# A Mamba layer whose gate, projections and softplus steps are placed one step later, with one wait moved to the head of the next task's front

## The chip, the cores and the metric

The kernel runs on one core of one Trainium2 chip. A core has TensorE (PE), VectorE (DVE), ScalarE (ACT), GpSimd (POOL) and SyncE (SP), each with its own queue of instructions, which meet only at semaphores. The metric is the device time of one execution in microseconds (us); lower is better.

## The reference

Four layers in a row work on `x` of shape (2, 64, 256, 256), each of the form `x = x + layer(groupnorm(x))`: an attention-like 3x3 layer, a Mamba layer, a gated layer with an 8x8 FFT filter, and an 8x8 DCT with rounding. The change lies in the Mamba layer alone, which runs two Mamba blocks with a layer norm after each over the 65,536 positions of each of the 2 batch elements:

```python
xr = x @ in_w.T
u, res = (xr[..., :d_in], xr[..., d_in:])        # d_in = 128
u = _silu(causal_conv4(u) + conv_b)
xdbl = u @ xproj_w.T
delta = softplus(xdbl[..., :dt_rank] @ dt_w.T + dt_b)
Bm, Cm = ...                                      # 16 states each, from xdbl
h = exp(delta * A) * h + delta * Bm * u           # along the positions
y = sum over states of h * Cm, + u * D
y = (y * _silu(res)) @ out_w.T                    # then layer norm
```

## The kernel before

Only `mamba_layer` matters here. It cuts the positions into `NK` = 64 chunks of T = 1024. A task is one chunk of one block (`l` = 0 or 1) of one batch element (`b`), so there are 256 tasks; they run one after another, the second block one chunk behind the first. The loop body ("turn") holds four tasks, and each engine runs the same `main(t, before, after, done)` for every task: `t` is the task that is scanned now, `before` the one whose back part (gate, output projection, norm) is finished meanwhile, `after` the one whose front part (projections, delta) is made ready.

A task has N = 16 states, numbered n = 0 to 15, in Q = 4 groups of four; a tile of [128, 1024] holds 32 channels times 4 states, so four tiles `j` hold the 128 channels. For each n:

- ACT makes `da` = exp(delta * A) from the broadcast `d_bc` (`decay`, L1174), in the order `DECAYS`: 0 to 7, 12, 13, 8, 14, 9, 10, 15, 11. For n = 8 to 11 the result goes to a PSUM tile `px`.
- DVE makes the product `px` = B * `du_bc` (L1303, "product n") and scans it (L1309, "scan n"). For n = 8 to 11 POOL has made the product (`xs`, L1349), and DVE only scans.
- POOL multiplies `h` with the broadcast C (L1357, "product n of POOL"), and PE sums four of them into `py` (`add_y`, L1016). PE spreads the rows of B into `px` (`spread_b`, L1002) for states 0, 4 and 12.

The front of task `after`, in its order of dependence: PE `front_u` (L973) into the PSUM tile `pm`; ACT `front_silu`: table load, two Silus into `u` (L1092), later two into the gate `sr` (L1098), table load back; PE `front_res` (L981) into `pm` between them; PE `front_bc` (`pm` <- `u`, `w_bc`, L944), ACT `front_bc` copies it to `cf` (L1106); PE `front_dt` (`pm` <- `u`, `w_dt`), then ACT Abs and Relu (`front_abs`, L1117 and L1118), Exp (`front_exp`, L1122), Ln (`front_ln`, L1126); POOL `front_dl` adds `delta` (L1324) and `front_du` multiplies `du` (L1331). SP then broadcasts: `spread_c(t, 3)`, four `d_bc` (L895), `b_bc` between them, four `du_bc` (L901) with `c_bc` 0 between the first and the second.

`skip` on PE (`py` <- `u`, `w_skip`) opens the sum `py` of task `t`; it waits for DVE's gate of the task before, which reads `py`. The gate (L1276) multiplies `py` with `sr` and signals `yg_done`. `u` and `sr` have two buffers each, taken by the parity of the task.

Where the parts of `before` and `after` stand among the 16 steps is written by hand, in `GATE_AT`, `STATS_AT`, `OUT_AT`, `DL_AT`, `DU_AT`, `ZN_AT` (after which n on DVE or POOL) and in the order of calls in `main` of PE and ACT. SP waits in `spread_c` for POOL's product 4q - 5 of the task, ahead of everything queued behind it, and in `spread_du` for DVE's product 12 + j. A task counts its signals with `nth`: `t.nth()` is the number of tasks up to and with `t`, so `after.nth() - 2` is that of `before`.

Of the kernel before, what the change touches and what calls it, by code (L numbers as in the profile page):

```python
# [682 lines left out]
def mamba_layer(nc, dram, bn1, bn2, L, T):  # L683
# [12 lines left out]
    with ctx:  # L696
# [3 lines left out]
        def sem(name):  # L700
            return ctx.enter_context(nc.semaphore(name))
# [84 lines left out]
        yg_done = sem("y_gated")  # L786
# [4 lines left out]
        du_done = sem("du_ready")  # L791
# [1 line left out]
        gnorm = GroupNorm(nc, ctx, "l1", bn1, pair, pm)  # L793
        block = ctx.enter_context(nc.Block())

        GATE_AT, STATS_AT = 2, 6
        OUT_AT, DL_AT, DU_AT, ZN_AT = 0, 6, 7, 13
        POOL_X_AT = {0: 0, 2: 1, 3: 2, 5: 3}

        DECAYS = (0, 1, 2, 3, 4, 5, 6, 7, 12, 13, 8, 14, 9, 10, 15, 11)  # L800
# [139 lines left out]
        def _(pe):  # L940
            def halves(out, w, rhs, start=True, stop=True):
                for i in range(2):
                    cut = slice(i * HALF, (i + 1) * HALF)
                    last = nc.tensor.matmul(out[:, cut], w, rhs[:, cut], start=start, stop=stop)  # L944
                return last
# [15 lines left out]
            def front_u(t, now):  # L961
                if t.l == 0:
                    pe.wait_ge(hx_done[t.b], t.k + 1)
                else:
                    pe.wait_ge(hy_done, t.k * 4 + 2 * t.b + 2)
                if now and now.from_(2):
                    pe.wait_ge(rs_done, now.nth(0, 2) - 4)
                elif now:
                    pe.wait_ge(soft, now.nth(1, 4))
                for i in range(2):  # L970
                    for m in range(2):
                        at = 2 - 2 * m + i * HALF
                        last = nc.tensor.matmul(pm[:, i * HALF:(i + 1) * HALF], w_tap[t.l][:, m, :],  # L973
                                                tile_of(t)[:, at:at + HALF], start=(m == 0), stop=(m == 1))
                    last.then_inc(u_ps, 1)
# [8 lines left out]
            def front_bc(t):  # L984
                pe.wait_ge(sr_done, t.nth(1, 2))
                halves(pm[64 * t.par:64 * t.par + 64, :], w_bc[t.l][:, :], u[t.par]).then_inc(proj_ps, 1)

            def front_dt(t):
                pe.wait_ge(cf_done, t.nth())
                halves(pm, w_dt[t.l][:, :], u[t.par]).then_inc(proj_ps, 1)  # L990
# [20 lines left out]
            def add_y(t, q):  # L1011
                pe.wait_ge(m2_done, t.nth(4 * q + 3, N))
                for i in range(2):
                    cut = slice(i * HALF, (i + 1) * HALF)
                    for j in range(J):
                        last = nc.tensor.matmul(py[32 * j:32 * j + 32, cut], ysel[:, :], h[:, (4 * q + j) % 8, cut],  # L1016
                                                start=False, stop=(q == Q - 1))
                last.then_inc(y_sum, 1)
# [9 lines left out]
            def back_var(t):  # L1028
                pe.wait_ge(zc_done, t.nth(1, 2))
                halves(pm, ones64, sq).then_inc(var_ps, 1)  # L1030

            def main(t, before, after, done):
                if after:
                    front_u(after, t)
                if before:
                    add_y(before, 3)
                spread_b(t, 1)
                if after:
                    front_res(after)
                    front_bc(after)  # L1040
                skip(t)
                if after:
                    front_dt(after)
                add_y(t, 0)
                if before:
                    back_z(before, t, after)
                add_y(t, 1)
                spread_b(t, 3)
                if before:
                    back_var(before)  # L1050
                add_y(t, 2)
                if after:
                    spread_b(after, 0)
# [12 lines left out]
        def _(act):  # L1066
# [18 lines left out]

            def front_silu(t):
                if t.from_(2):
                    act.wait_ge(du_done, t.nth() - 2)
                for i in range(2):
                    cut = slice(i * HALF, (i + 1) * HALF)  # L1090
                    act.wait_ge(u_ps, t.nth(i, 2))
                    nc.scalar.activation(u[t.par][:, cut], pm[:, cut], ACT.Silu, bias=conv_b[t.l]).then_inc(u_done, 1)  # L1092
                for i in range(2):
                    cut = slice(i * HALF, (i + 1) * HALF)
                    act.wait_ge(res_ps, t.nth(i, 2))
                    if i == 0 and t.from_(2):
                        act.wait_ge(yg_done, t.nth() - 2)
                    nc.scalar.activation(sr[t.par][:, cut], pm[:, cut], ACT.Silu).then_inc(sr_done, 1)  # L1098
                act.preload_act_table_set("natural_log_exp_and_others")

            def front_bc(t):
                act.wait_ge(proj_ps, t.nth(0, 2))
                if t.from_(2):
                    act.wait_ge(c_out, 16 * (t.nth() - 2))
                rows = slice(64 * t.par, 64 * t.par + 64)
                nc.scalar.activation(cf[rows, :], pm[rows, :], ACT.Copy).then_inc(cf_done, 1)  # L1106
# [6 lines left out]
            def front_abs(t):  # L1113
                act.wait_ge(proj_ps, t.nth(1, 2))
                if t.from_(1):
                    act.wait_ge(du_done, t.nth() - 1)
                nc.scalar.activation(sp[:, :], pm[:, :], ACT.Abs, bias=dt_b[t.l]).then_inc(soft, 1)  # L1117
                nc.scalar.activation(delta[:, :], pm[:, :], ACT.Relu, bias=dt_b[t.l]).then_inc(soft, 1)  # L1118

            def front_exp(t):  # L1120
                act.wait_ge(soft, t.nth(0, 4))
                nc.scalar.activation(sp[:, :], sp[:, :], ACT.Exp, scale=-1.0).then_inc(soft, 1)  # L1122

            def front_ln(t):
                act.wait_ge(soft, t.nth(2, 4))
                nc.scalar.activation(sp[:, :], sp[:, :], ACT.Ln, bias=one_c[:, :]).then_inc(soft, 1)  # L1126
# [34 lines left out]
            def decay(t, n):  # L1161
                if n < J:
                    act.wait_ge(d_in[n], 16 * t.nth())
                if n in POOL_X:
                    out = px[(t.par + n) % 2]
                    act.wait_ge(scanned, t.nth(n - 2, N))
                else:
                    out = da_of(t, n)
                    at = TILED.index(n) - 4
                    if at >= 0:  # L1170
                        act.wait_ge(scanned, t.nth(TILED[at], N))
                    elif t.from_(1):
                        act.wait_ge(scanned, t.nth(TILED[at], N) - N)
                nc.scalar.activation(out[:, :], d_bc[:, n % J, :], ACT.Exp,  # L1174
                                     scale=a_neg[t.l][:, n:n + 1]).then_inc(da_done, 1)
# [6 lines left out]
            def main(t, before, after, done):  # L1182
                if not isinstance(t.turn, int) and t.c == -2:
                    act.preload_act_table_set("natural_log_exp_and_others")
                decay(t, 3)
                if after and after.l == 0:
                    norm_hx(after)
                decay(t, 4)
                if before:
                    keep_state(before, 3)  # L1190
                decay(t, 5)
                decay(t, 6)
                if after:
                    front_silu(after)
                decay(t, 7)
                if after:
                    front_bc(after)
                decay(t, 12)
                keep_state(t, 0)
                if after:  # L1200
                    front_abs(after)
                decay(t, 13)
                if after:
                    front_exp(after)
                decay(t, 8)
                if after:
                    front_ln(after)
                decay(t, 14)
                decay(t, 9)
                decay(t, 10)  # L1210
                decay(t, 15)
                decay(t, 11)
                if before:
                    back_z(before)
                keep_state(t, 1)
                if before:
                    back_ln(before)
                    back_rstd(before)
                for n in range(3):
                    if after:  # L1220
                        decay(after, n)
                    if n == 0:
                        keep_state(t, 2)
                if before:
                    back_norm(before)
# [1110 lines left out]
```

## Time and profile before

| | before |
|---|---|
| median of 3 runs | 20746.32 us (20743.88 to 20749.07) |
| the profiled execution's own time | 20746.32 us |
| its span in the profile | 20744.5 us |
| busy, share of the span | PE 66%, DVE 87%, ACT 55%, POOL 86% |
| granted TensorE clock, mean | 0.749 |
| Mamba layer | the middle of the span; in 3000 to 15000 us: DVE 90%, POOL 91%, ACT 59%, PE 63% busy, granted clock 0.69, 16 DMA engines 50% |

Busy time is the time in which an engine worked on an instruction; "issue" is idle time in which the engine waited for nothing that the profile shows. A bracket behind a row of the timeline gives the idle time ahead of it and what ended it. The granted clock is the TensorE clock as a share of 2.4 GHz; here it is 0.50 or 1.00.

### The profile page before, as it was taken

The page shows a single profiled execution, that of the slowest core. Times are in us where ns is not written, and L with a number is a line of the kernel's source. Part 1 is how long each engine was busy: PE and PEld are TensorE (multiplying, and loading weights), DVE is VectorE, ACT ScalarE, POOL GpSimd, SP SyncE. Part 2 cuts the span into 40 slices and gives each one's busy share as a digit, 9 for nine tenths or more (in the row PEclk, how much of TensorE's full clock was granted, in tenths as well). Part 3 has the DMA queues.
Part 4 walks back from the last instruction along what each step waited for, and adds up shares of the span by engine and source line. Part 5 has one row for each costly group of instructions (what it writes and reads, how often), then busy time and mean ns, then how long its engine had stood idle before and what let it go on. Part 6 is the DMA issues. An engine that isn't in the chain of part 4 may idle for free. (4 is left out here: it accounts for less than half of the span.)

```text
span 20744.5 us, 181970 instructions
## 1 busy us (share of the span) xinstructions
PE 13763.5 (66%) x46050; PEld 4919.7 (24%) x46050; DVE 18101.0 (87%) x11642; ACT 11422.1 (55%) x12716; POOL 17752.5 (86%) x7608
## 2 busy tenths in 40 slices
PE   4885666666666666666666666666666668888885
PEld 2331111111111111111111111111111124444444
DVE  5778889888998989988899989999899978888896
ACT  1115555555555555555555555555555546666663
POOL 3778999999999999998999999999999968888891
PEclk8886666766666666666666667776666679999997
DMA  3224554455455545544554455455544521111113
GB/s 118 94 89 122 128 127 123 125 128 128 124 125 129 126 122 130 128 125 122 128 129 124 125 129 128 125 126 128 129 123 125 127 59 30 30 30 30 30 26 134
DMA packets 615783, 2243.08 MB, mean 108 GB/s; under 512 B 74881, under 2 KB 92147, under 8 KB 591091
## 3 DMA queue, kind: packets, MB, share of 16 engines
q1 hardware_dynamic: 610146, 2232.63, 41.7%
q10 hardware_dynamic: 5265, 7.14, 0.1%
q14 instruction: 339, 2.78, 0.0%
q8 instruction: 33, 0.54, 0.0%
HBM read 990.77 MB, written 174.96 MB: 56 GB/s over the span
## 5 line engine op out<-in xcount | busy, mean ns | idle before, releaser
L1357 POOL TENSOR_TENSOR h<-h,c_bc 128x1024 f32<-128x1024 f32 x4096 | 9574.8, 2356 | 879.5 <-DVE h L1309 866.9
L1309 DVE TENSOR_TENSOR_SCAN h<-da,state,px 128x1024 f32<-128x1024 f32 x3072 | 7210.1, 2347 | 398.5 <-DVE px L1303 159.6
L1174 ACT ACTIVATE da<-d_bc,a_neg 128x1024 f32<-128x1024 f32 x3072 | 3523.6, 1147 | 3134.3 <-DVE h L1309 3108.8
L1016 PE MATMUL py<-h,ysel 128*32 128x512 f32 x16384 | 2724.6, 797 | 2730.7 <-POOL h L1357 2730.7
L1303 DVE TENSOR_TENSOR px<-px,du_bc 128x1024 f32<-128x1024 f32 x3072 | 3783.5, 1232 | 823.8 <-issue 308.9
L1946 POOL TENSOR_TENSOR acc<-acc,ta 128x1024 f32<-128x1024 f32 (+1 forms) x1040 | 2426.4, 2341 | 484.6 <-DVE acc L1846 360.8
L1309 DVE TENSOR_TENSOR_SCAN h<-px,state,xs 128x1024 f32<-128x1024 f32 x1024 | 2349.2, 2336 | 309.2 <-ACT px L1174 307.1
L1002 PE MATMUL px<-cf,bsel 32*128 32x512 f32 x3072 | 1363.2, 978 | 1689.0 <-DVE h L1309 1689.0
L1349 POOL TENSOR_TENSOR xs<-du_bc,b_bc 128x1024 f32<-128x1024 f32 x1024 | 2417.0, 2360 | 0.0
L1846 DVE SCALAR_TENSOR_TENSOR p_c<-zb,w_dw,p_c 128x1024 f32<-128x1024 f32 (+1 forms) x1560 | 1986.9, 1274 | 43.7 <-PE p_c L1618 11.4
L1016 PEld LDWEIGHTS py<-h,ysel 128*32 128x32 f32 x16384 | 502.0, 129 | 4528.0 <-POOL h L1357 3369.2
L1745 ACT ACTIVATE ta<-zb,w_dw 128x1024 f32<-128x1024 f32 (+1 forms) x1040 | 1170.0, 1130 | 312.6 <-POOL acc L1946 291.0
L1601 PE MATMUL p_i<-basis,v 128*128 128x128 f32 x6144 | 970.0, 295 | 382.6 <-ACT zb L1724 372.2
L1174 ACT ACTIVATE px<-d_bc,a_neg 128x1024 f32<-128x1024 f32 x1024 | 1122.6, 1112 | 83.6 <-DVE h L1309 81.9
L678 POOL TENSOR_TENSOR apr<-apr 128x1024 f32<-128x1024 f32 x325 | 824.4, 2545 | 389.9 <-DVE apr L657 384.5
L1618 PE MATMUL p_c<-zb,diag 128*128 128x512 f32 x2064 | 1006.9, 622 | 166.1 <-DVE acc L1846 131.3
L973 PE MATMUL pm<-hx,w_tap 128*128 128x512 f32 x1024 | 732.3, 880 | 542.0 <-ACT hx L1082 542.0
L1324 POOL TENSOR_TENSOR delta<-delta,sp 128x1024 f32<-128x1024 f32 x256 | 600.7, 2346 | 541.8 <-ACT sp L1126 541.8
L944 PE MATMUL pm<-u,w_bc 128*64 128x512 f32 x1024 | 925.1, 1059 | 176.0 <-ACT sr L1098 176.0
L1135 ACT ACTIVATE yg<-pm,eps_c 128x1024 f32<-128x1024 f32 x256 | 285.3, 1115 | 1303.5 <-PE pm L944 1303.5
L1002 PEld LDWEIGHTS px<-cf,bsel 32*128 32x128 f32 x3072 | 333.6, 265 | 2762.3 <-DVE h L1309 2333.2
L1601 PEld LDWEIGHTS p_i<-basis,v 128*128 128x128 f32 x6144 | 784.4, 194 | 814.1 <-ACT zb L1724 558.0
(222 smaller groups left out, 20673.4 us busy)
## 6 DMA issues: line engine op xcount, KB each, us to landing
d_bc<-delta SPq DMA_DIRECT2D x1024, 512.0 KB, 8.4
du_bc<-du SPq DMA_DIRECT2D x1024, 512.0 KB, 8.7
c_bc<-c_rows_dram SPq DMA_DIRECT2D x1024, 512.0 KB, 5.6
b_bc<-c_rows_dram SPq DMA_DIRECT2D x256, 512.0 KB, 8.0
hx<-x_dram SPq DMA_DIRECT2D x252, 256.5 KB, 6.1
st_x<-in_x_dram SPq DMA_DIRECT2D x32, 1024.0 KB, 4.9
ax<-in_x_dram SPq DMA_DIRECT2D x64, 512.0 KB, 3.4
xr<-x_dram SPq DMA_DIRECT2D x64, 512.0 KB, 5.8
```

The source lines that it names most:

```text
L1002: last = nc.tensor.matmul(px[(t.par + q // 3 + q) % 2][:, cut], bsel[rows, q, :], cf[rows, cut], start=True, stop=True)
L1016: last = nc.tensor.matmul(py[32 * j:32 * j + 32, cut], ysel[:, :], h[:, (4 * q + j) % 8, cut], start=False, stop=(q == Q - 1))
L1174: nc.scalar.activation(out[:, :], d_bc[:, n % J, :], ACT.Exp, scale=a_neg[t.l][:, n:n + 1]).then_inc(da_done, 1)
L1303: nc.vector.tensor_tensor(out=x[:, :], in0=b[:, :], in1=du_bc[:, j, :], op=ALU.mult).then_inc(m1_done, 1)
L1309: nc.vector.tensor_tensor_scan(h[:, n % 8, PAD:T + PAD], a[:, :], x[:, :], state[:, 2 * t.l + t.b, n:n + 1], ALU.mult, ALU.add).then_inc(s ...
L1349: nc.gpsimd.tensor_tensor(out=xs[i][:, :], in0=du_bc[:, n % J, :], in1=b_bc[:, :], op=ALU.mult).then_inc(xs_done, 1)
L1357: nc.gpsimd.tensor_tensor(out=h[:, n % 8, 0:T], in0=h[:, n % 8, PAD:T + PAD], in1=c_bc[q % 2][:, :], op=ALU.mult).then_inc(m2_done, 1)
L1601: last = nc.tensor.matmul(p_i[:, c], v[j // 2 % 2][:, j % 2, c], basis[:, 1, :], start=True, stop=True)
L1618: last = nc.tensor.matmul(p_c[odd(s, u)][:, i * 512:i * 512 + rows * W], diag[:, oc, t, :], zb[b][:, oc, y:y + rows, dx:dx + W], start=(t ...
L1745: nc.scalar.activation(ta[odd(s, u)][t][:, 0:n * W].rearrange("p (y x) -> p y x", y=n), zb[b][:, oc, y:y + n, dx:dx + W], ACT.Identity, sc ...
L1846: nc.vector.scalar_tensor_tensor(out=out, in0=zb[b][:, oc, y:y + n, dx:dx + W], scalar=w_dw[:, oc, m:m + 1], in1=other, op0=ALU.mult, op1= ...
L1946: nc.gpsimd.tensor_tensor(out=acc[h][oc][:, c], in0=acc[h][oc][:, c], in1=ta[o][t][:, c], op=ALU.add).then_inc(added, 1)
```

## The change

Five edits, all in `mamba_layer`:

- DVE: the gate of the task before goes from behind scan 2 to behind scan 3 (`GATE_AT`).
- POOL: `delta` and `du` of the next task go one product later each (`DL_AT`, `DU_AT`).
- PE: the order `res`, `bc`, `skip`, `dt`, `add_y(t, 0)` becomes `res`, `skip`, `bc`, `add_y(t, 0)`, `dt`.
- ACT, `front_silu`: the wait for `du_done` at its head becomes the wait for `yg_done`, which stood ahead of the first half of `sr`.
- ACT, `main`: `cf`, Abs with Relu, Exp and Ln of the next task are placed later among the decays: `cf` behind decay 12 and `keep_state`, Abs and Relu behind decay 13, Exp behind decay 8, Ln behind decays 14 and 9.

```diff
-        GATE_AT, STATS_AT = 2, 6
-        OUT_AT, DL_AT, DU_AT, ZN_AT = 0, 6, 7, 13
+        GATE_AT, STATS_AT = 3, 6
+        OUT_AT, DL_AT, DU_AT, ZN_AT = 0, 7, 8, 13
...
                 if after:
                     front_res(after)
-                    front_bc(after)
                 skip(t)
                 if after:
+                    front_bc(after)
+                add_y(t, 0)
+                if after:
                     front_dt(after)
-                add_y(t, 0)
                 if before:
                     back_z(before, t, after)
...
             def front_silu(t):
                 if t.from_(2):
-                    act.wait_ge(du_done, t.nth() - 2)
+                    act.wait_ge(yg_done, t.nth() - 2)
...
                     act.wait_ge(res_ps, t.nth(i, 2))
-                    if i == 0 and t.from_(2):
-                        act.wait_ge(yg_done, t.nth() - 2)
...
                 decay(t, 7)
-                if after:
-                    front_bc(after)
                 decay(t, 12)
                 keep_state(t, 0)
                 if after:
-                    front_abs(after)
+                    front_bc(after)
                 decay(t, 13)
                 if after:
-                    front_exp(after)
+                    front_abs(after)
                 decay(t, 8)
                 if after:
-                    front_ln(after)
+                    front_exp(after)
                 decay(t, 14)
                 decay(t, 9)
+                if after:
+                    front_ln(after)
                 decay(t, 10)
```

## Rows read from the trace of the kernel before

**Rows 1.** Windows: us, then busy time of PE, PEld, DVE, ACT, POOL; clock, DMA share, GB/s.
```profile
3000.00:15000.00 12000.00, 7576.99 (x21856) 2137.38 (x21856) 10810.97 (x5973) 7072.63 (x7643) 10922.41 (x4707) 0.69 0.50 126
```

**Rows 2.** Groups by line of DVE, 3000 to 15000 us: busy, mean ns, idle before.
```profile
L1303 DVE TENSOR_TENSOR px<-px,du_bc 128x1024 f32<-128x1024 f32 x2429 | 2991.5, 1232 | 622.3 <-issue 248.9 <-PE px L1002 214.3 <-DMA du_bc<-du 36.6
L1309 DVE TENSOR_TENSOR_SCAN h<-px,state,xs 128x1024 f32<-128x1024 f32 x809 | 1856.2, 2336 | 240.4 <-ACT px L1174 238.4
```

**Rows 3.** Timeline of DVE in one task: start, duration, instruction, idle before.
```profile
6913.64 1.20 DVE L1276 TENSOR_TENSOR yg<-py,sr 128x1024 f32<-128x1024 f32 x1
6914.76 1.22 DVE L1303 TENSOR_TENSOR px<-px,du_bc 128x1024 f32<-128x1024 f32 x1
6916.10 2.35 DVE L1309 TENSOR_TENSOR_SCAN h<-da,state,px 128x1024 f32<-128x1024 f32 x1
...
6931.22 2.35 DVE L1309 TENSOR_TENSOR_SCAN h<-da,state,px 128x1024 f32<-128x1024 f32 x1
6934.80 2.35 DVE L1309 TENSOR_TENSOR_SCAN h<-px,state,xs 128x1024 f32<-128x1024 f32 x1 [1.23 <-ACT px L1174]
6937.91 6.84 DVE L1309 TENSOR_TENSOR_SCAN h<-px,state,xs 128x1024 f32<-128x1024 f32 x3 [0.76 <-ACT px L1174]
6945.34 1.23 DVE L1303 TENSOR_TENSOR px<-px,du_bc 128x1024 f32<-128x1024 f32 x1 [0.60 <-PE px L1002]
...
6957.83 2.35 DVE L1309 TENSOR_TENSOR_SCAN h<-da,state,px 128x1024 f32<-128x1024 f32 x1
6964.64 1.23 DVE L1303 TENSOR_TENSOR px<-px,du_bc 128x1024 f32<-128x1024 f32 x1 [4.46 <-issue]
```

**Rows 4.** Timeline of ACT in the same task.
```profile
6914.93 1.28 ACT L1092 ACT_TABLE_LOAD   x1
6916.22 1.27 ACT L1092 ACTIVATE u<-pm,cols 128x512 f32<-128x512 f32 x2
...
6920.78 0.60 ACT L1098 ACTIVATE sr<-pm 128x512 f32<-128x512 f32 x1 [1.11 <-PE pm L981]
...
6925.14 1.02 ACT L1106 ACTIVATE cf<-pm 64x1024 f32<-64x1024 f32 x1 [1.30 <-PE pm L944]
...
6933.65 1.11 ACT L1174 ACTIVATE px<-d_bc,a_neg 128x1024 f32<-128x1024 f32 x1
6934.69 1.14 ACT L1126 ACTIVATE sp<-sp,one_c 128x1024 f32<-128x1024 f32 x1
```

**Rows 5.** Timeline of PE in the same task.
```profile
6916.96 3.78 PE L981 MATMUL pm<-hx,w_res 64*128 64x512 f32 x4 [2.06 <-ACT u L1092]
6921.43 3.68 PE L944 MATMUL pm<-u,w_bc 128*64 128x512 f32 x4 [0.69 <-ACT sr L1098]
6925.03 2.87 PE L944 MATMUL py<-u,w_skip 128*128 128x512 f32 x4
6927.74 1.88 PE L944 MATMUL pm<-u,w_dt 128*128 128x512 f32 x4
6929.55 1.92 PE L1016 MATMUL py<-h,ysel 128*32 128x512 f32 x16
...
6940.61 3.54 PE L1016 MATMUL py<-h,ysel 128*32 128x512 f32 x16 [6.79 <-POOL h L1357]
```

**Rows 6.** Timeline of POOL in the same task.
```profile
6935.91 2.35 POOL L1324 TENSOR_TENSOR delta<-delta,sp 128x1024 f32<-128x1024 f32 x1 [2.69 <-ACT sp L1126]
```

**Rows 7.** SP's queue in the same task, and the landing times of tile `du_bc`.
```profile
6941.27 5.65 SPq L895 DMA_DIRECT2D d_bc<-delta  x3
...
6951.66 0.54 SPq L901 DMA_DIRECT2D du_bc<-du  x1
...
DMA to landing us min/median/max: 6.7/8.7/13.8
```

**Rows 8.** Windows during PE's `bc` and `dt` (columns as in rows 1).
```profile
6921.40:6925.00 3.60, 3.57 (x4) 0.75 (x4) 3.44 (x3) 2.43 (x2) 3.60 (x2) 0.50 0.36 146
6926.90:6929.60 2.70, 2.70 (x11) 0.99 (x13) 2.58 (x2) 0.40 (x2) 2.70 (x2) 1.00 0.22 49
```

## The prediction

> **What bounds the kernel now.** I read the windows first, to find the layer and its rate, then the groups by line, then the timeline of one task engine by engine, and last the queue of transfers. The change touches only the Mamba layer, 256 tasks of 1024 positions. Over 12,000 us of it VectorE (DVE) is busy 90%, GpSimd (POOL) 91%, ScalarE (ACT) 59% and TensorE (PE) 63% [rows 1]. DVE's products (L1303) occur 2429 times there, twelve to a task [rows 2]: 202.4 tasks, 59.3 us each. Neither DVE nor POOL is full: what counts is who waits for whom. DVE's two groups show it [rows 2]: per task, 238.4/202.4 = 1.18 us wait for an ACT decay (scans 8 and 9), 214.3/202.4 = 1.06 us for TensorE's spread of B (the product of step 12), 248.9/202.4 = 1.23 us of "issue" (mostly the loop's edge), 0.18 us for a `du_bc` transfer.
>
> I follow one task, with times as us after 6900. DVE gates the task before at 13.64 to 14.84, runs scan 3 from 16.10, scan 7 from 31.22 to 33.57, waits 1.23 and runs scan 8 at 34.80, scans 9 to 11 from 37.91 to 44.75, product 12 at 45.34, scan 15 from 57.83 to 60.18 [rows 3]. Meanwhile ACT and PE make the front of the next task, and POOL and the transfers carry it on:
>
> - ACT: table load 14.93, `u` 16.22, second half of the gate `sr` 20.78 to 21.38, `cf` 25.14, decay 8 33.65, the logarithm 34.69 to 35.83 [rows 4].
> - PE: `res` 16.96 to 20.74, `bc` 21.43 to 25.11, `skip` 25.03, `dt` 27.74 to 29.62, `add_y(0)` 29.55 (1.92 us), `add_y(1)` 40.61, after 6.79 us of waiting for POOL's product 7 [rows 5].
> - POOL adds `delta` from 35.91 to 38.26 after 2.69 us of waiting for the logarithm [rows 6]. SP issues the `d_bc` transfers from 41.27, `du_bc` 0 at 51.66; a landing takes 8.7 us in the median [rows 7], so `du_bc` 0 is there at 60.36, just when scan 15 ends (60.18).
>
> So two chains meet at the end of a task: DVE's own row of scans, and the front chain table load, `u`, `res`, `bc`, `cf`, `dt`, logarithm, `delta`, broadcasts. Only at the loop's edge (every fourth task) does DVE start later, 64.64, after 4.46 us of "issue" [rows 3].
>
> **The change, part by part.**
>
> 1. *The gate goes behind scan 3, and `u` waits for it.* In the old code ACT's first Silu waits for `du_done` of two tasks back, long past; the wait for the gate stands at `sr`. In the new code ACT stops at the very head of the front for `yg_done` at `after.nth() - 2`, which is the gate of the task `before`, and that gate now comes one product and scan later. Scan 3 begins 1.12 us earlier without the gate ahead of it (13.64 to product 3 at 14.76), ends at 16.10 + 2.35 - 1.12 = 17.33, and the gate ends at 18.44 (it starts some 0.1 before the scan's end, as at 13.64). ACT was free at 14.93. Its queue is in order: behind the wait stand the table load, both Silus, decays 7 and 12, `cf` and all of the front. Load and `u` follow: 18.44 + 0.09 + 1.29 = 19.82 instead of 16.22: 3.6 us later. For DVE alone the gate's move costs nothing: the same instruction between other scans.
>
> The Silu is the first activation that needs the other table, and the row shows its load starting only as decay 6 ends, with `u` 0.01 us behind it [rows 4]. I take the load to stay behind the new wait. The Trainium skill (ScalarE: Activation LUTs, "Table sets: the hidden batching unit") says that the compiler puts a load before an activation that needs one; placed between wait and activation that gives my 3.6 us, placed ahead of the wait 2.3 us.
>
> 2. *PE's order.* `res` starts 3.6 later, 20.56 to 24.34. `skip` now fills the hole until `sr` is done (21.38 + 3.6 = 24.98), but it is longer than the hole, and `bc` waits for it. In the trace PE's granted clock was 0.50 (1.2 GHz) through `bc` and 1.00 (2.4 GHz) in `dt` [rows 8]; it rose after the four pieces of `res`, the four of `bc` and two of `skip`. With the order changed these ten are `res`, `skip` and half of `bc`: `skip` takes 3.6 at the low clock (25.03 - 21.43, what `bc` takes from start to start), `bc` 2 x 0.92 + 2 x 0.47 = 2.8 us (quarters of `bc` and of `dt`). So `bc` ends at 24.26 + 3.6 + 2.8 = 30.66, against 25.11. The Trainium skill (TensorE: Matmul & The Clock Gate, Part 1) has the clock rise once the array is kept busy; since `res`, `skip` and `bc` now follow without a hole, it could rise earlier, and I price that below as a rival.
>
> 3. *ACT's order.* Load, decay 7, decay 12 and `keep_state` end by 24.98 + 3.6 = 28.6, before `bc`; putting them ahead of `cf` costs nothing. `cf` runs 30.7 to 31.7, decay 13 hides behind. `add_y(0)` (1.92) runs 30.6 to 32.5 while `cf` runs, and delays `dt` by 0.8: `dt` 32.5 to 34.4. Before, four activations (Abs, Relu, decay 13, Exp) stood between `dt`'s end at 29.62 and decay 8 at 33.65, 4.03 us, so 1.01 each. Now there are two: decay 8 at 34.4 + 2.05 = 36.45, done 37.55. Scan 8 starts at 37.6 instead of 34.80: 2.8 us late. Exp, decay 14 and decay 9 follow (39.5 to 40.6), so scan 9 starts at 40.65 instead of 37.91; scans 10 and 11 run behind it to 40.65 + 6.84 = 47.5.
>
> 4. *POOL's order.* Product 7 now runs right after scan 7 (33.6 to 36) instead of behind `delta`. So `add_y(1)` is over long before scan 10 ends, and PE spreads B during scan 11: product 12's wait, 0.60 here and 1.06 in the mean, shrinks to about 0.1. Product 12 starts at 47.6 against 45.34: DVE's own row is 2.25 us longer here; with the mean waits (1.18 + 1.06 before, 4.0 + 0.7 + 0.1 after) 2.6. I take 2.4. The logarithm, now behind decays 14 and 9, ends at 41.7, not 35.83. `delta` ends at 44.1, product 8 and `du` behind it at 48.8, before SP wants it.
>
> 5. *Transfers.* `c_bc` 3 waits for product 7 and no longer holds SP back, so the first `d_bc` goes at 44.2 against 41.27: 2.9 later. The queue behind it is the same (51.66 - 41.27 = 10.39), so `du_bc` 0 is issued at 54.6 and lands at 63.3 against 60.36: 2.9 later. POOL has ten instructions from 44.1 at some 2.3 each, until 67.2, as the next scan 0 ends (63.3 + 3.7, as from product 3 to the end of scan 3): no third bound.
>
> Sum: the three tasks within a turn are bound by `du_bc`, 192 x 2.9 = 557; the one at the loop's edge, where the transfer has landed, by DVE's row, 64 x 2.4 = 154. Together 711 us on the profiled 20746.3 (its span is 20744.5; it is also the median of the runs), 21,457; I say 21,450, +3.4%. The pipeline's first and last tasks are costed like the others. Bounds of the open prices: the load ahead of the wait gives 1.3 us less a task (21,120); both `skip` and `bc` wholly at 1.2 GHz give 0.9 us more (21,680).
>
> **Rivals.**
>
> A. *The clock rises before `skip`.* Then `skip` and `bc` take 1.9 each, `bc` ends at 28.2, `cf` starts at 28.6, `dt` ends at 32.1, the first `d_bc` goes some 0.6 us later than now: 256 x 0.6 = 150, 20,900. For it: no hole behind `res`. Against it: 0.69 us was the only hole before, and the clock stayed low across it.
>
> B. *The wait for the gate costs nothing* (the change does not do what I read in it). In the old code `sr` waits for the same gate, and it was PE that it was seen waiting for. Were `u` at 16.22 still, decay 8 would end at 34.55 (against 34.76) and product 12 lose its 1.06 us; but the logarithm would end at 38.8 and `d_bc` go at 41.2, as now, so within a turn the transfer gives nothing. Only the loop's edge gains 1.2: 64 x 1.2 = 77, 20,670, and 20,440 if landings are quick enough for all 256. It decides if ACT gets past the wait by 14.9; against it stand 3.5 us between that and the gate's end.
>
> C. *Everything cancels*: load ahead of the wait and an early clock together bring `d_bc` to 41.3, no change, 20,750.
>
> **How the numbers follow.** The forecast has 0.76 (a fifth of it with the early load, near 21,120), A 0.09, B 0.08, C 0.04; 0.03 is for a longer time than all of these. The likeliest gives 21,450. From 21,050 to 21,730 leaves out A, B, C and a little on top, about 2 in 10. A run of this kernel tells 0.2% (41 us) from no change; slower than that are the forecast, A and the rest, 0.88; same 0.04; faster 0.08.
>
> **What would show it.** ACT idle 3.5 us ahead of the Silu table load, released by DVE's gate L1276, in every task. PE's `skip` right behind `res`, `bc` ending nearly 16 us after decay 6. DVE waiting about 4 us for ACT ahead of scan 8, and hardly for PE ahead of product 12. POOL idle over 5 us ahead of `delta`. A task of about 61.9 us. I am wrong if the idle ahead of the table load is missing, if PE's clock is high in `skip`, or if DVE catches up between product 12 and the next task because landings are shorter than 8.7 us.

## The result, and the profile after

The change made the kernel slower: 21261.6 us in the median (21254.4 to 21276.5, 4 runs) against 20747.7 (20743.9 to 20751.3, 4 runs) beside it, a ratio of 1.0249 with a 95% interval of 1.0231 to 1.0267. The profiled execution has a span of 21257.5 us, 513 more than before. The forecast was 21,450, its range 21,050 to 21,730.

In the rows after the change most lines of the Mamba layer have a number one lower: the scan is L1308, the product L1302, the gate L1275. First the page's busy times, then the window that answers to [rows 1] and VectorE's groups that answer to [rows 2].

```profile
PE 13465.4 (63%) x46050; PEld 4898.2 (23%) x46050; DVE 18104.5 (85%) x11642; ACT 11369.7 (53%) x12716; POOL 17731.2 (83%) x7608
```

```profile
3000.00:15000.00 12000.00, 7099.07 (x21093) 2049.83 (x21094) 10436.93 (x5763) 6782.04 (x7372) 10529.03 (x4544) 0.72 0.50 122
```

```profile
L1308 DVE TENSOR_TENSOR_SCAN h<-px,state,xs 128x1024 f32<-128x1024 f32 x782 | 1795.1, 2337 | 805.2 <-ACT px L1173 805.2
L1302 DVE TENSOR_TENSOR px<-px,du_bc 128x1024 f32<-128x1024 f32 x2344 | 2886.1, 1231 | 442.6 <-issue 225.8 <-DMA du_bc<-du 112.0 <-DVE h L1308 7.5
```

DVE does the same work (18,104 us against 18,101) and every engine is busy for a smaller share: the time went into waits. 2344/12 = 195.3 tasks fit into the 12,000 us, 61.4 us each, against 59.3. Per task the wait of scans 8 and 9 for ScalarE's decays went from 1.18 us to 805.2/195.3 = 4.12; product 12's wait for TensorE, 1.06 before, is gone from the row; the wait for `du_bc` went from 0.18 to 0.57. That is 2.94 - 1.06 + 0.39 = 2.3 us more, and "issue" gives 0.07 back: 2.2, against the 2.1 by which a task is longer.

One task of the changed kernel, where DVE's gate is at 20.12 (us after 6900; it answers to 13.64 in [rows 3]). DVE:

```profile
6917.86 2.35 DVE L1308 TENSOR_TENSOR_SCAN h<-da,state,px 128x1024 f32<-128x1024 f32 x1
6920.12 1.20 DVE L1275 TENSOR_TENSOR yg<-py,sr 128x1024 f32<-128x1024 f32 x1
...
6939.95 2.35 DVE L1308 TENSOR_TENSOR_SCAN h<-px,state,xs 128x1024 f32<-128x1024 f32 x1 [3.71 <-ACT px L1173]
6942.97 6.83 DVE L1308 TENSOR_TENSOR_SCAN h<-px,state,xs 128x1024 f32<-128x1024 f32 x3 [0.67 <-ACT px L1173]
6949.83 1.23 DVE L1302 TENSOR_TENSOR px<-px,du_bc 128x1024 f32<-128x1024 f32 x1
...
6964.89 1.23 DVE L1302 TENSOR_TENSOR px<-px,du_bc 128x1024 f32<-128x1024 f32 x1 [0.23 <-DMA du_bc<-du]
```

ScalarE in the same task, answering to [rows 4]:

```profile
6916.44 1.15 ACT L1173 ACTIVATE da<-d_bc,a_neg 128x1024 f32<-128x1024 f32 x1 [2.66 <-DVE h L1308]
6921.42 1.28 ACT L1093 ACT_TABLE_LOAD   x1 [3.84 <-DVE yg L1275]
6922.72 1.27 ACT L1093 ACTIVATE u<-pm,cols 128x512 f32<-128x512 f32 x2
...
6933.10 1.03 ACT L1105 ACTIVATE cf<-pm 64x1024 f32<-64x1024 f32 x1 [1.63 <-PE pm L944]
...
6938.80 1.12 ACT L1173 ACTIVATE px<-d_bc,a_neg 128x1024 f32<-128x1024 f32 x1
```

TensorE ([rows 5]), and the windows of its `skip` and `bc` ([rows 8]):

```profile
6923.46 3.78 PE L981 MATMUL pm<-hy,w_res 64*128 64x512 f32 x4 [4.93 <-ACT u L1093]
6927.17 3.78 PE L944 MATMUL py<-u,w_skip 128*128 128x512 f32 x4
6930.88 2.11 PE L944 MATMUL pm<-u,w_bc 128*64 128x512 f32 x4
6932.91 1.92 PE L1016 MATMUL py<-h,ysel 128*32 128x512 f32 x16
6934.77 1.98 PE L944 MATMUL pm<-u,w_dt 128*128 128x512 f32 x4
```

```profile
6927.20:6930.80 3.60, 3.60 (x5) 1.14 (x4) 3.44 (x3) 3.50 (x4) 2.80 (x2) 0.50 0.00 0
6931.00:6932.90 1.90, 1.90 (x4) 0.44 (x4) 1.87 (x2) 0.47 (x2) 1.90 (x2) 0.93 0.00 0
```

GpSimd ([rows 6]) and SP's queue ([rows 7]):

```profile
6944.07 2.35 POOL L1323 TENSOR_TENSOR delta<-delta,sp 128x1024 f32<-128x1024 f32 x1 [5.41 <-ACT sp L1125]
```

```profile
6946.51 5.22 SPq L895 DMA_DIRECT2D d_bc<-delta  x3
...
6956.61 0.54 SPq L901 DMA_DIRECT2D du_bc<-du  x1
```

Read them in the order of dependence. The last decay ahead of the front ends at 17.59; ScalarE then idles 3.84 us, and what ends that is DVE's gate, which ends at 21.32. Only then come the table load, `u`, `res`. `skip` follows `res` at the low clock (3.78 us), `bc` runs mostly at the high one (2.11), `cf` starts 1.63 us after ScalarE was free for it, decay 8 ends at 39.92 and scan 8 starts at 39.95. Product 12 follows scan 11 (42.97 + 6.83 = 49.80) at once. `du_bc` 0 is issued at 56.61, and product 0 of the next task starts with it at 64.89, 0.23 us after DVE was ready.

### The profile page after: what moved, and what is told of

The parts are those of the page before. It is cut to its first block and busy times, and to the rows that moved or that the text cites. A ratio compares the mean times of both kernels' runs of the same rounds, so it can differ in the third digit from the quotient of the medians.

```text
span 21257.5 us, 181716 instructions
## 1 busy us (share of the span) xinstructions
PE 13465.4 (63%) x46050; PEld 4898.2 (23%) x46050; DVE 18104.5 (85%) x11642; ACT 11369.7 (53%) x12716; POOL 17731.2 (83%) x7608
## 5 line engine op out<-in xcount | busy, mean ns | idle before, releaser
L1308 DVE TENSOR_TENSOR_SCAN h<-da,state,px 128x1024 f32<-128x1024 f32 x3072 | 7209.9, 2347 | 398.6 <-DVE px L1302 163.5
L1302 DVE TENSOR_TENSOR px<-px,du_bc 128x1024 f32<-128x1024 f32 x3072 | 3782.5, 1231 | 604.1 <-issue 275.0
L1016 PE MATMUL py<-h,ysel 128*32 128x512 f32 x16384 | 2542.8, 749 | 1672.9 <-POOL h L1356 1672.9
L1308 DVE TENSOR_TENSOR_SCAN h<-px,state,xs 128x1024 f32<-128x1024 f32 x1024 | 2350.6, 2337 | 1040.1 <-ACT px L1173 1040.1
L1002 PE MATMUL px<-cf,bsel 32*128 32x512 f32 x3072 | 1260.2, 907 | 2082.6 <-DVE h L1308 2081.9
L981 PE MATMUL pm<-hx,w_res 64*128 64x512 f32 x512 | 481.8, 1094 | 724.5 <-ACT u L1093 724.5
L944 PE MATMUL py<-u,w_skip 128*128 128x512 f32 x1024 | 928.3, 1060 | 2.8 <-DVE yg L1275 2.8
```

Of the source, the lines that this page charges most:

```text
L1002: last = nc.tensor.matmul(px[(t.par + q // 3 + q) % 2][:, cut], bsel[rows, q, :], cf[rows, cut], start=True, stop=True)
L1302: nc.vector.tensor_tensor(out=x[:, :], in0=b[:, :], in1=du_bc[:, j, :], op=ALU.mult).then_inc(m1_done, 1)
L1308: nc.vector.tensor_tensor_scan(h[:, n % 8, PAD:T + PAD], a[:, :], x[:, :], state[:, 2 * t.l + t.b, n:n + 1], ALU.mult, ALU.add).then_inc(s ...
```

## The experiments

Ratios are against runs of the kernel before on the same chip (20,744 to 20,766 us in the median), with 95% intervals. Theory G is the prediction's: the loss comes from the front waiting for the moved gate.

**The wait alone, the gate alone.** The first has both edits of the wait and keeps `GATE_AT` = 2, the second is one number.

```diff
# e1_wait_only
-                    act.wait_ge(du_done, t.nth() - 2)
+                    act.wait_ge(yg_done, t.nth() - 2)
...
-                    if i == 0 and t.from_(2):
-                        act.wait_ge(yg_done, t.nth() - 2)
# e2_gate_only
-        GATE_AT, STATS_AT = 2, 6
+        GATE_AT, STATS_AT = 3, 6
```

> The kernel before, with only the wait of front_silu changed: yg_done ahead of u instead of du_done, none ahead of sr; the gate stays behind scan 2. Theory G (the loss of the change is that the front waits for a gate that now comes a step later): the gate ends at 14.84 and ScalarE is free for the table load at 14.93, so the wait is over when it is reached; no idle time ahead of the load, 20,750 within 40 us. Rival W (the wait at the head of the front costs by itself, wherever the gate is): over 0.3% slower, idle time ahead of the load.

> The kernel before, with only the gate moved behind scan 3. Theory G: the first half of sr starts at 19.07 in the old trace, after the moved gate would end (18.44), so nobody waits; 20,750 within 40 us. Rival P (the gate's place costs by itself, through skip and what stands behind it on TensorE, or through VectorE's row): slower by half of the change's 2.5% or more.

Measured: 20,762 us, ratio 1.000 (0.999 to 1.0009), and 20,754 us, 1.000 (0.999 to 1.001). Neither shows a cost by itself, and in neither trace does ScalarE wait for the gate; rivals W and P are out.

**Both together,** on the kernel before with all orders old.

```diff
# e3_gate_and_wait
-        GATE_AT, STATS_AT = 2, 6
+        GATE_AT, STATS_AT = 3, 6
...
-                    act.wait_ge(du_done, t.nth() - 2)
+                    act.wait_ge(yg_done, t.nth() - 2)
...
-                    if i == 0 and t.from_(2):
-                        act.wait_ge(yg_done, t.nth() - 2)
```

> The kernel before with both: the gate behind scan 3 and the front waiting for it, all other orders old. Theory G: the front starts 3.6 us late; in the old order GpSimd's product 7 and with it SP's c_bc, the broadcasts and TensorE's spread of B stand behind delta, so nearly all of it arrives at the end of the task: 3.5 x 256 = 900 us, about 21,640; that is, the new orders of TensorE, ScalarE and GpSimd give back some 400 us of it. Rival O (the new orders are what costs): near 20,750.

Measured: 21,687 us, 1.0448 (1.0430 to 1.0465). Two edits that cost nothing each cost 4.5% together, and the other three edits of the change give back 21,687 - 21,262 = 425 us of it, as Theory G had it (some 400). Its waits over the same 12,000 us, with the time in total, the number of waits and the longest:

```profile
POOL delta L1322 <- ACT sp L1124: 1116.6, 190, 6.9
DVE h L1307 <- ACT px L1172: 963.2, 380, 5.4
ACT L1092 <- DVE yg L1274: 732.8, 191, 3.8
DVE px L1301 <- PE px L1002: 167.6, 190, 1.7
```

732.8/191 = 3.84 us a task ahead of the table load turn into 963.2/190 = 5.07 ahead of scans 8 and 9 (1.18 before), and product 12 keeps 0.88.

**The changed kernel with the gate put back.**

```diff
# e4_after_gate2, on the changed kernel
-        GATE_AT, STATS_AT = 3, 6
+        GATE_AT, STATS_AT = 2, 6
```

> The changed kernel with the gate put back behind scan 2 (the wait at the head of the front stays, and is over when reached). Theory G: the loss is gone; decay 8 in time with before, product 12 no longer waits for TensorE, the broadcasts as early as before: 20,600 to 20,750. Rival O (the new orders cost): over 21,000.

Measured: 20,330 us, 0.9792 (0.9776 to 0.9808). The loss is gone, as G says, and more: what is left of the change (the new orders, and the wait, which is free with the gate at its old place) is worth 2.1%, where I had expected at most 0.8%.

```profile
ACT L1093 <- DVE yg L1275: 21.9, 27, 1.5
DVE h L1308 <- ACT px L1173: 96.9, 187, 0.7
DVE px L1302 <- DMA du_bc<-du: 98.7, 168, 1.7
```

The wait ahead of the table load is down to 21.9 us, that of scans 8 and 9 to 96.9/208 = 0.47 us a task (2498 products, 208 tasks), and none is left ahead of product 12. I had held that the landings of `du_bc` would eat this gain; they cost 98.7/208 = 0.47 us a task, against 0.18 before.

**The table load ahead of the wait.**

```diff
# e5_after_preload, on the changed kernel
             def front_silu(t):
+                act.preload_act_table_set("silu_and_others")
                 if t.from_(2):
                     act.wait_ge(yg_done, t.nth() - 2)
```

> The changed kernel with the Silu table load asked for ahead of the wait for the gate, so that it runs in ScalarE's idle time. Theory V (VectorE's own row, held at scan 8 by the front, sets a task's length; the du_bc transfers had slack of their own): the front is 1.3 us earlier, the wait ahead of scan 8 falls from 3.4 to some 2.1 us, and 256 x 1.3 = 330 us come back: 20,930. Rival T (the prediction's: within a turn the landing of du_bc 0 sets it, 2.9 us late): that landing moves by the same 1.3 us, and the loop's edge by the same; the time is the same, but DVE's waits ahead of scan 8 would turn into waits for du_bc instead of going away. Rival L (the table load is hidden anyway): 21,260.

Measured: 20,884 us, 1.0062 (1.0045 to 1.0078), 377 us less than the changed kernel.

```profile
DVE h L1309 <- ACT px L1174: 528.3, 402, 3.2
DVE px L1303 <- DMA du_bc<-du: 114.0, 192, 1.6
```

In 2406/12 = 200.5 tasks, the wait of scans 8 and 9 fell from 4.12 to 2.63 us; that for `du_bc` stayed at 0.57. Rival L is out, and the wait ahead of scan 8 went away as V says. Between V and T this run does not decide: a landing that comes earlier by as much as VectorE's row leaves the wait for `du_bc` as it was, and that is what was seen. The two chains moved together, and either can set the length here.

The table load is 1.28 us, yet about 1.5 us of a task came back. The rest is in TensorE's rows; in the changed kernel `skip` took 1062 ns a piece (one matmul of 512 columns) and `bc` 694:

```profile
L944 PE MATMUL py<-u,w_skip 128*128 128x512 f32 x804 | 713.9, 1041 | 0.0
L944 PE MATMUL pm<-u,w_bc 128*64 128x512 f32 x804 | 427.8, 657 | 0.0
```

That is 4 x (21 + 37) ns = 0.23 us less between `u` and `cf`, and 1.28 + 0.23 = 1.5.

**GpSimd's order alone.**

```diff
# e6_pool_only
-        OUT_AT, DL_AT, DU_AT, ZN_AT = 0, 6, 7, 13
+        OUT_AT, DL_AT, DU_AT, ZN_AT = 0, 7, 8, 13
```

> The kernel before with only delta and du one product later on GpSimd. Product 7 then comes ahead of delta: product 12's wait for TensorE (1.06 us a task) goes, and SP, no longer held by c_bc 3, sends the first d_bc up to 2.9 us earlier. Theory V: 256 x 1.06 = 270 us less, 20,480. Rival T (transfers set the length): the earlier transfers give more, up to 2.9 us in three of four tasks, 20,200. Rival D (delta one product later is delta late): 20,750 or slower.

Measured: 20,492 us, 0.9866 (0.9849 to 0.9882).

```profile
L1303 DVE TENSOR_TENSOR px<-px,du_bc 128x1024 f32<-128x1024 f32 x2472 | 3043.8, 1231 | 403.1 <-issue 260.2 <-DVE h L1309 18.1 <-DMA du_bc<-du 2.4
DVE h L1309 <- ACT px L1174: 263.6, 325, 1.6
```

Product 12's wait is out of the row, and `du_bc` with 2.4 us as good as out; the gain, 1.07 us a task, is product 12's wait and nothing for the earlier transfers. For the kernel before, Theory V holds and T does not.

**TensorE's order alone, ScalarE's order alone.** The edits are those of the change, each by itself on the kernel before.

```diff
# e7_pe_only
                     front_res(after)
-                    front_bc(after)
                 skip(t)
                 if after:
+                    front_bc(after)
+                add_y(t, 0)
+                if after:
                     front_dt(after)
-                add_y(t, 0)
# e8_act_only
                 decay(t, 7)
-                if after:
-                    front_bc(after)
                 decay(t, 12)
                 keep_state(t, 0)
                 if after:
-                    front_abs(after)
+                    front_bc(after)
                 decay(t, 13)
                 if after:
-                    front_exp(after)
+                    front_abs(after)
                 decay(t, 8)
                 if after:
-                    front_ln(after)
+                    front_exp(after)
                 decay(t, 14)
                 decay(t, 9)
+                if after:
+                    front_ln(after)
```

> The kernel before with only TensorE's new order (res, skip, bc, add_y, dt). Skip (3.6 us at the low clock) is longer than the hole ahead of bc (0.7 us), half of bc then runs at the high clock: bc ends 2 us later, dt 2 us later, decay 8 too: 256 x 1.9 = 490, 21,240. Rival H (skip fits the hole): 20,750 or less.

> The kernel before with only ScalarE's new order among the decays. Decay 8 then stands two activations earlier (no decay 13 or Exp ahead of it behind Relu), at 31.7 instead of 33.65, and decay 9 ahead of the logarithm at 33.7: the waits of scans 8 and 9, 1.18 us a task, go: 256 x 1.18 = 300, 20,450; the logarithm ends as before (35.9), product 12 still waits 1.06 us. Rival N (the logarithm two places later delays delta and the transfers): 20,750 or slower.

Measured: 20,902 us, 1.0063 (1.0046 to 1.0080), and 21,124 us, 1.0169 (1.0152 to 1.0186). For TensorE the sign was right and the size was not. `skip` takes 1041 ns a piece, and `bc` 639, where I had put (2 x 920 + 2 x 470)/4 = 695. More of `bc` ran at 2.4 GHz than I had taken; why is not shown. Idle time of TensorE ahead of `res` does not explain it: it is 315.5/200 = 1.58 us a task here and 342.3/208 = 1.65 in `e4_after_gate2`, where `bc` takes 695 ns a piece in the same order.

```profile
L944 PE MATMUL py<-u,w_skip 128*128 128x512 f32 x800 | 709.3, 1041 | 0.0
L944 PE MATMUL pm<-u,w_bc 128*64 128x512 f32 x800 | 411.7, 639 | 0.0
DVE h L1310 <- ACT px L1175: 411.2, 399, 2.6
DVE px L1304 <- PE px L1002: 151.0, 200, 1.3
```

The wait of scans 8 and 9 grew to 411.2/200 = 2.06 us a task, by 0.88 and not by 1.9, and that of product 12 shrank by 0.3.

For ScalarE I had the sign wrong, and rival N (a later logarithm) is what happened. Its order alone removes the wait I meant it to remove and makes a larger one:

```profile
DVE h L1309 <- ACT px L1174: 3.9, 17, 0.3
DVE px L1303 <- PE px L1002: 740.0, 197, 4.8
POOL delta L1324 <- ACT sp L1126: 611.5, 197, 4.1
```

Scans 8 and 9 wait no more (3.9 us), but product 12 waits 740.0/197 = 3.76 us for TensorE, and GpSimd 611.5/197 = 3.10 us for the logarithm, against 1.94 before (393.5 us in 203 waits). The logarithm comes two places later, so does `delta`, and with the old `DL_AT` GpSimd's product 7 stands behind `delta`; `add_y(1)` waits for product 7, and the spread of B behind `add_y(1)` holds product 12. DVE now arrives there earlier than before and waits longer.

**ScalarE's and GpSimd's orders together** (`e9_act_pool`: the edits of `e6_pool_only` and `e8_act_only`), without TensorE's and without gate and wait; and a variant (`e10_best`) with `cf`, Abs, Exp and Ln at their old places.

```diff
# e10_best, on the kernel of GpSimd's order alone
-        DECAYS = (0, 1, 2, 3, 4, 5, 6, 7, 12, 13, 8, 14, 9, 10, 15, 11)
+        DECAYS = (0, 1, 2, 3, 4, 5, 6, 7, 12, 13, 8, 9, 14, 10, 15, 11)
...
                 decay(t, 13)
+                decay(t, 8)
                 if after:
                     front_exp(after)
-                decay(t, 8)
-                if after:
                     front_ln(after)
-                decay(t, 14)
                 decay(t, 9)
+                decay(t, 14)
```

> The kernel before with the new orders of ScalarE and GpSimd together, TensorE's order, the gate and the wait as before. Theory C (the two orders need each other: with ScalarE's alone the logarithm is 1.2 us later and, through delta, GpSimd's product 7, add_y 1 and the spread of B, holds product 12 by 3.8 us; with product 7 ahead of delta that path is cut): no waits ahead of scans 8 and 9 (1.18) and none ahead of product 12 (1.06), 256 x 2.24 = 570 us less than before, 20,180; TensorE's order is then worth the 150 us by which the changed kernel with the gate put back (20,330) is longer. Rival S (the effects add up: 1.0169 x 0.9866): 20,815.

> The kernel before with delta and du one product later on GpSimd, and on ScalarE only decay 8 ahead of Exp, and decay 9 ahead of decay 14 (the order of DECAYS changed to match): cf, Abs, Exp and Ln keep their old places, so the logarithm ends as before, 1.2 us earlier than in the other kernel of this call. Theory C with VectorE's row as the bound: decay 8 a step earlier takes most of the 1.28 us of waits of scans 8 and 9 that GpSimd's order alone has left: 256 x 1.1 = 280 us less than its 20,492, 20,200. Rival T (the transfers, now 1.2 us earlier than in the other kernel, set the length): 20,100 or less, and faster than the other kernel by over 100 us.

Measured: 20,229 us, 0.9745 (0.9732 to 0.9758), and 20,285 us, 0.9770 (0.9756 to 0.9783). Alone, the two orders cost 1.7% and gain 1.3%; together they gain 2.55%, so they do not add up: GpSimd's cuts the path on which ScalarE's loses. The first is 100 us faster than the changed kernel with its gate put back (20,330), which besides has TensorE's order and the moved wait. The second, with an earlier logarithm, is slower than the first, which speaks against rival T. The waits for ScalarE's decays, of the first and then of the second, show what it lost:

```profile
DVE h L1309 <- ACT px L1174: 2.8, 12, 0.3
DVE h L1308 <- ACT px L1174: 88.4, 172, 0.8
```

In the second, decay 9 stands behind Exp and the logarithm, and scans 8 and 9 wait 88.4/208.3 = 0.42 us a task (2500/12 = 208.3 tasks). Its wait for `du_bc` is smaller (6.0 us against 46.7 in the 12,000), and so is that of the gate for TensorE (none against 34.7), together 0.36 us a task. So the waits account for 0.06 of the 56/256 = 0.22 us a task by which it is slower; the rest is not shown.

**The logarithm one place earlier in the best of them.**

```diff
# e11_ln_early, on e9_act_pool; DECAYS as in e10_best
-                decay(t, 14)
                 decay(t, 9)
                 if after:
                     front_ln(after)
+                decay(t, 14)
```

> The kernel with ScalarE's and GpSimd's new orders (20,229), and decay 14 behind the logarithm instead of ahead of decay 9 (DECAYS changed to match). The logarithm should end up to 1.0 us earlier; decay 9 waits for scan 7 in either order. GpSimd's wait ahead of delta (54 us in 12,000) and VectorE's for du_bc (47) go, 0.48 us a task at most: 256 x 0.3 = 80 us, 20,150. Rival (VectorE's own row and the loop's edge are what is left, and the front has slack): 20,230.

Measured: 20,174 us, 0.9726 (0.9712 to 0.9739), the fastest of all, 2.7% under before and 5.1% under the changed kernel.

```profile
L1303 DVE TENSOR_TENSOR px<-px,du_bc 128x1024 f32<-128x1024 f32 x2519 | 3102.4, 1232 | 473.7 <-issue 306.7 <-DMA du_bc<-du 17.4 <-DVE h L1309 13.1
DVE h L1309 <- ACT px L1174: 0.9, 5, 0.2
```

2519/12 = 209.9 tasks in 12,000 us, 57.2 us each. Of VectorE's waits for others hardly any is left; the largest idle time is "issue", mostly at the loop's edge, 306.7/209.9 = 1.46 us a task.

## Why the prediction was right, and where its sum was off

*Gate and wait.* Right, and the cause. The idle time ahead of the table load is 3.84 us in the task shown, 3.6 in the forecast, and its releaser is the gate. The edits alone give 1.000 each, together 1.0448; with the gate put back the changed kernel gains. The table load stayed behind the wait, as taken; asked for ahead of the wait it is 377 us cheaper, where I had put 330. The Trainium skill (ScalarE: Activation LUTs, "Table sets: the hidden batching unit") says that the compiler puts a load before every activation that needs one; the trace agrees, with the load's end 0.02 us ahead of `u`. Rival B, the wait that costs nothing, is refuted by the same row; where the gate does come before ScalarE is free, it does cost nothing.

*TensorE's order.* Right in the changed kernel: `skip` at 1.2 GHz (granted clock 0.50 in the task shown), `bc` at both levels, 694 ns a piece in the mean against the 695 taken. That the two agree so closely is luck: the forecast counted ten matmuls until the clock rises, but in the same order `bc` takes 639 ns in `e7_pe_only`, 657 in `e5_after_preload` and 695 in `e4_after_gate2`, so that count does not settle it. In the old trace the clock rose after `res`, `bc` and half of `skip`; in the task shown here it rose after `res`, `skip` and a small part of `bc`. Rival A, a rise ahead of `skip`, did not happen: closing a hole of 0.69 us did not bring it forward that far. The Trainium skill (TensorE: Matmul & The Clock Gate, Part 1) has the clock rise once the array is kept busy; both traces agree with that much.

*ScalarE's and GpSimd's orders.* The places were right: scans 8 and 9 wait, at 4.12 us a task instead of 4.7; product 12 does not, instead of 0.1; GpSimd idles 5.41 us ahead of `delta`, over 5 in the forecast. What the forecast did not say is that these orders are a gain which the gate and the wait hide: 425 us on top of those two, 2.1% with the gate put back. The 4.5% that gate and wait cost and this gain make the 2.5% measured.

*Transfers: the step that failed.* The forecast said "the three tasks within a turn are bound by `du_bc`, 192 x 2.9 = 557". The transfers were as late as predicted: counted from the end of scan 2 and in the mean over the layer, the first `d_bc` leaves at 27.0 us before and at 30.1 after, 3.1 later, where I had 2.9, and `du_bc` 0 is issued at 37.2 and at 40.2 and lands at 45.6 and at 48.5, 2.9 later. The step that failed is that a landing 2.9 us later makes a task 2.9 us longer: the sum took the room between that landing and the end of scan 15 as nothing. It came from the median landing of all four `du_bc`, 8.7 us, and from a single task, one at the loop's edge, where VectorE waits for something else; the wait for `du_bc` was 0.18 us in the mean. The landing of `du_bc` 0 in that task, by the view of its tile over just that issue, is shorter:

```profile
DMA to landing us min/median/max: 8.3/8.3/8.3
```

And in the mean there was more room. Before, `du_bc` 0 is issued 37.2 us after scan 2's end and scan 15 ends at 46.4: 9.1 us for a landing of 8.3, so 0.8 us were used up first, and 2.9 - 0.8 = 2.1 us are what a task grew by. After, 40.2 and 48.3 leave 8.1 us: the landing and VectorE's own row now end together within 0.2 us, and VectorE waits for one of the four `du_bc` 190 times in 195 tasks, 112.0/195.3 = 0.57 us a task. (In the task shown above the landing is 64.89 - 56.61 = 8.28 us, and DVE waits 0.23.) So the transfers do bind, as forecast, but later and by less; the prediction's own sign of being wrong, landings shorter than 8.7 us, came true in part.

VectorE's row grew less than forecast too: by 2.94 - 1.06 = 1.9 us instead of 2.4. A task became 2.1 us longer, not 2.8: 256 x 2.1 = 538, near the 513 by which the span grew, against a forecast of 711. Both terms of the sum were too large, and the range was wide enough for them. (The 61.9 us that it named for a task does not follow from its sum, 59.3 + 711/256 = 62.1; measured were 61.4.) GpSimd's order alone, with earlier transfers, gained just product 12's wait, which shows that in the kernel before the transfers were not the bound.

*Rival C,* that all cancels, would have needed the early load and an early clock; neither was there.

What stays open is why `bc` takes between 639 and 695 ns a piece in one and the same order, and which of the two chains, VectorE's row or the landing of `du_bc`, sets a task's length in the changed kernel; no run moved one without the other.

## What to carry to other kernels

A wait moved to the head of a long in-order stretch costs what everything behind it waits, and only if what it waits for comes later than the queue gets there: price the pair, since each edit alone may read as free. When two engines feed one another, an order that removes one wait can lengthen another (here 1.18 us ahead of scans 8 and 9 went, and the wait ahead of product 12 grew from 1.06 to 3.76); follow the path that the moved step also feeds before you count the gain. Before calling a transfer the bound, look for a wait on it: a landing that fits the end of a task to a few tenths is no proof when the row of waits shows 0.18 us.

## What the runs showed of the hardware

The mean granted TensorE clock was higher in the slower kernel (0.771 against 0.749): a lower clock does not go with a longer time here, and TensorE was busy for only 63% of the span in the slower and 66% in the faster. VectorE's "issue" time, mostly at the loop's edge, stands in every version: 207.5/200.5 = 1.03 us a task with the load ahead of the wait, 225.8/195.3 = 1.16 in the changed kernel, 1.46 in the fastest, and 312.6/197.1 = 1.59 with ScalarE's order alone. No run here tried to remove it, and in the fastest kernel it is the largest wait that VectorE has left.
